# A macaron layer on one NeuronCore: stored first FFN, transposed expert outputs, paired remainders and no GpSimd drain

## The chip, the cores and the metric

The kernel is one program on 1 core of a Trainium2 chip. Its engines are TensorE (PE), VectorE (DVE), ScalarE (ACT), GpSimd (POOL) and SyncE (SP), which here only issues DMAs. The metric is the device time of one execution in microseconds (us); the median of several runs is compared.

## What is computed

The input x is 4 x 512 tokens of 128 values, in float32. The layer is half an FFN, attention, and half an FFN again, each on the layer-normed x and added to it:

```python
x = x + 0.5 * _L0_ffn_ref(_layernorm(x, axis=-1), gate_w, w1, b1, w2, b2)
x = x + _L0_attn_ref(_layernorm(x, axis=-1), Wq, bq, Wk, bk, Wv, bv, Wo, bo)
x = x + 0.5 * _L0_ffn_ref(_layernorm(x, axis=-1), gate_w, w1, b1, w2, b2)
# inside the FFN: 8 experts, 320 slots each (capacity), DFF = 512
expert_idx = jnp.argmax(probs, axis=-1)
ranks = jnp.cumsum(mask, axis=0) - 1.0
keep = (ranks < capacity) * mask
h = jax.nn.relu(jnp.einsum('ecd,edh->ech', dispatch, w1) + b1[:, None, :])
expert_out = jnp.einsum('ech,ehd->ecd', h, w2) + b2[:, None, :]
ans = jnp.einsum('tec,ecd->td', combine_weights, expert_out)
```

Each token goes to one expert at most, weighted by its probability; a token whose rank in its expert is 320 or more goes to none. The attention has 16 heads of 64 values, is causal, and has a tanh on q, k, v and on its result.

## The kernel before

Every engine has its own instruction stream, written out by hand, and streams meet only in semaphores. So the order of the code within an engine's function is the order of its work.

**Routing.** The 2,048 tokens are 16 tiles of 128. For the first FFN they come in three groups (FIRST: tiles 0 to 3, 4 to 7, 8 to 15). VectorE normalises a group (ln_stats, ln_scale, ln_apply; the power -0.5 in between is GpSimd's, inv_std), TensorE transposes it (turn_first) and computes the logits (logits), ScalarE copies and exponentiates, VectorE picks the expert (choose), TensorE counts ranks (rank_tokens), and VectorE turns them into slot numbers idx (take_ranks, place). GpSimd then scatters each tile of rows to its slots in DRAM (dispatch, L322). A row of 130 values is the token, its number (NUM) and its weight (WT, half the probability). Slots that no token takes were filled before with zeros and a token number out of bounds (L245).

**Experts.** The function experts(phase) stands once in each engine's stream and runs for phase 0 (first FFN) and phase 1 (second). Per expert e:
- SyncE loads its 320 rows into XE in two DMAs (L240, 256 rows; L241, the last 64) and reloads W1 and W2, which are double-buffered.
- TensorE transposes the rows (tokens, L556 to L559) and multiplies with W1 (hidden, L568: 4 matmuls of 320 columns, into 4 PSUM banks). Then come the outputs (L580): the hidden values are the stationary operand and W2 moves, 3 blocks of slots x 4 matmuls of 128 columns.
- ScalarE applies bias and relu (L416).
- VectorE copies the transposed tokens from PSUM (L906), in phase 0 splits a part of the attention weights in two (L931, L933), multiplies b2 by the token weights (weigh_bias, L914), and forms Y = outputs x weight + that bias (L925).
- GpSimd scatters Y to the token rows with three indirect DMAs that add in DRAM (L333): to xmid in phase 0, which SyncE has filled with a copy of x (L264), and to the output in phase 1. It issues an expert's DMAs once its Y is ready (y_ready).

TensorE's order is hidden(e+1), tokens(e+2), outputs(e). After phase 0 SyncE waits for the last scatters (scattered_by) and loads xmid back as X (L279); x_stats begins the attention's layer norm with it. A power-of-two scale for the split weights needs a maximum over all partitions, GpSimd's partition_all_reduce (L347); VectorE's five steps on it (L991 to L995) stand ahead of experts(0).

**keep_busy** lets TensorE run matmuls without use while it waits.

**The end.** All streams run in one nc.Block, which ends with a drain of each engine and a barrier. In the profile these stand under L89.

The kernel's own lines for the outputs and their scatter:

```python
last = mm(ybank[0:m, P * j:P * j + P], hT[e % 2][:, ft, P * j:P * j + m], W2[e % 2][:, ft, :],
          start=ft == 0, stop=ft == FT - 1)
...
pool.indirect_dma_start(rows, bass.IndirectOffsetOnAxis(ap=XE[e][0:m, j, NUM:WT].bitcast(U32), axis=0),
                        Y[e % 2][0:m, j, :], None, bounds_check=NTOK - 1, oob_is_err=False,
                        compute_op=ALU.add).then_inc(y_sc[e % 2], 16)
```

## Time and profile before

| | us |
|---|---|
| median of 3 runs | 506.69 (506.02 to 507.67) |
| the profiled execution | 505.59 |
| its span | 503.7 |
| busy: PE, DVE, ACT, POOL | 412.0, 313.9, 236.6, 237.9 |
| first FFN: first dispatch to the last scatter's end | 20.7 to 108.5 |
| attention, with the second routing | 112.8 to 434.1 |
| second FFN: first load to the last scatter's end | 435.4 to 496.8 |

The profile is of one execution. The timeline has each instruction with its start and its duration in us, and behind them, in brackets, how long its engine idled before it and what ended that. The chain of waits goes back from the last instruction through what released each step. "issue" is time in which an engine waited for nothing that the profile shows. A q behind an engine's name is its sequencer, which issues ahead of the engine.

### The profile page before, as it was taken

How to read it: one execution, taken by the hardware profiler on the slowest of the kernel's cores; microseconds unless marked ns; L12 is line 12 of the kernel's file. 1: busy time of each engine (PE TensorE's matmuls, PEld its weight loads, DVE VectorE, ACT ScalarE, POOL GpSimd, SP SyncE). 2: the span in 40 equal slices, each digit the busy share in tenths (PEclk: the TensorE clock that was granted, in tenths of full speed). 3: DMA queues.
4: the chain of work that ended last, by engine and by line, in shares of the span. 5: the costliest groups of instructions: out<-in, count | busy, mean ns of one | idle time of the engine just before them, and what ended most of it. 6: DMA issues, size and time to landing. Idle time of an engine off the chain costs nothing.

```text
span 503.7 us, 11592 instructions
## 1 busy us (share of the span) xinstructions
PE 412.0 (82%) x4779; PEld 316.4 (63%) x4779; DVE 313.9 (62%) x794; ACT 236.6 (47%) x345; POOL 237.9 (47%) x181
## 2 busy tenths in 40 slices
PE   2752999706999999999999989999979885699960
PEld 1611687503677888687887668876768753268750
DVE  6981255635599877389898288897498855023330
ACT  1100433102867778477776458775567611053310
POOL 6472088851453453254443465342544430317783
PEclk9995899956999999999999989999999998699995
DMA  8813355336000000000000000000000000245531
GB/s 268 314 52 100 88 110 105 43 72 217 1 3 1 3 1 3 1 23 3 3 1 3 17 28 1 3 3 1 22 23 3 1 24 22 72 117 114 100 49 12
DMA packets 29660, 25.54 MB, mean 51 GB/s; under 512 B 3706, under 2 KB 26261, under 8 KB 29336
## 3 DMA queue, kind: packets, MB, share of 16 engines
q1 hardware_dynamic: 20976, 17.91, 12.0%
q0 software_dynamic: 6912, 4.23, 6.2%
q10 hardware_dynamic: 1720, 2.66, 1.5%
q8 instruction: 38, 0.62, 0.5%
q14 instruction: 14, 0.11, 0.1%
HBM read 16.86 MB, written 9.51 MB: 52 GB/s over the span
## 4 chain that ended last, share of the span: by engine, by line
PE 42%; DVE 24%; POOL 15%; issue 13%; DMA 3%; ACT 1%; POOLq 1%; SPq 0%; DVEq 0%
DVE Pl L1045 7%; PE sc L685 7%; DVE Ph L1040 6%; POOL xmid L333 5%; PE pj L654 5%; POOL out L333 5%; PE tT L734 4%; PE cx L717 4%; POOL disp L322 3%; PE cx L719 3%; PE cx L718 3%; PE pj L664 3%; PE tT L528 3%; PE sc L568 3%; PE pj L685 2%
## 5 line engine op out<-in xcount | busy, mean ns | idle before, releaser
L685 PE MATMUL sc<-Tq,Tk 64*128 64x128 f32 (+2 forms) x640 | 78.6, 345 | 0.0
L416 ACT ACTIVATE hT<-sc,RT 128x320 f32<-128x320 f32 x64 | 33.8, 528 | 90.4 <-PE sc L568 90.0
L717 PE MATMUL cx<-Vh,Ph 128*128 128x65 f16 x640 | 65.5, 195 | 12.2 <-DVE Pl L1045 6.3
L717 PEld LDWEIGHTS cx<-Vh,Ph 128*128 128x128 f16 x640 | 58.5, 97 | 18.3 <-DVE cn L1054 5.6
L685 PEld LDWEIGHTS sc<-Tq,Tk 64*128 64x128 f32 x640 | 62.3, 187 | 11.6
L1040 DVE CAST Ph<-Pf 128x1024 f16<-128x1024 f32 (+1 forms) x48 | 49.7, 1036 | 31.4 <-ACT Pf L475 31.2
L718 PE MATMUL cx<-Vl,Ph 128*128 128x64 f16 x640 | 65.2, 193 | 0.0
L719 PE MATMUL cx<-Vh,Pl 128*128 128x65 f16 x640 | 65.0, 193 | 0.0
L718 PEld LDWEIGHTS cx<-Vl,Ph 128*128 128x128 f16 x640 | 58.9, 99 | 0.3
L719 PEld LDWEIGHTS cx<-Vh,Pl 128*128 128x128 f16 x640 | 59.0, 98 | 0.0
L351 POOL TENSOR_TENSOR Vl<-Tv,Vh 128x512 f16<-128x512 f32 x16 | 19.2, 1198 | 74.1 <-ACT Vh L467 74.1
L333 POOL DMA_INDIRECT xmid<-Y,XE x24 | 39.6, 1649 | 22.1 <-DVE Y L925 15.3
L333 POOL DMA_INDIRECT out<-Y,XE x24 | 36.5, 1523 | 26.2 <-DVE Y L925 17.9
L580 PE MATMUL pj<-W,hT 128*128 128x128 f32 (+1 forms) x384 | 48.8, 280 | 0.0
L1040 DVE CAST Ph<-Wf 128x1024 f16<-128x1024 f32 (+1 forms) x48 | 42.6, 887 | 5.8 <-ACT Wf L475 5.8
L322 POOL DMA_INDIRECT disp<-XN,idx x32 | 32.6, 1020 | 28.1 <-DVE idx L898 14.4
L568 PE MATMUL sc<-xeT,W 128*128 128x320 f32 x128 | 42.2, 477 | 4.3 <-DVE xeT L906 3.0
L580 PEld LDWEIGHTS pj<-W,hT 128*128 128x128 f32 (+1 forms) x384 | 43.5, 173 | 3.4 <-issue 0.3
L351 POOL TENSOR_TENSOR Pl<-Wf,Ph 128x1024 f16<-128x1024 f32 x16 | 34.9, 2179 | 19.8 <-DVE Ph L1040 19.8
L351 POOL TENSOR_TENSOR Pl<-Pf,Ph 128x1024 f16<-128x1024 f32 x16 | 34.4, 2152 | 16.7 <-DVE Ph L1040 16.5
L523 PE MATMUL cx<-lower,onesb 128*128 128x512 bf16 x58 | 19.8, 515 | 26.5 <-DVE ve L839 17.4
L475 ACT ACTIVATE Wf<-sc,pshift 128x1024 f32<-128x1024 f32 x32 | 35.7, 1115 | 10.3 <-PE sc L685 7.6
(190 smaller groups left out, 1021.4 us busy)
## 6 DMA issues: line engine op xcount, KB each, us to landing
W<-in_L_ffn_w SPq DMA_DIRECT2D x32, 256.0 KB, 2.7
disp<-empty SPq DMA_DIRECT2D x2, 1300.0 KB, 7.7
XE<-disp SPq DMA_DIRECT2D x16, 130.0 KB, 2.4
X<-xmid SPq DMA_DIRECT2D x4, 256.0 KB, 4.1
out<-X SPq DMA_DIRECT2D x4, 256.0 KB, 2.3
XE<-disp SPq DMA_DIRECT2D x16, 32.5 KB, 2.3
X<-in_L_attn_states SPq DMA_DIRECT2D x2, 256.0 KB, 3.3
X<-in_L_attn_states SPq DMA_DIRECT2D x1, 512.0 KB, 7.3
```

Source lines behind the costliest of these rows:

```text
L322: pool.indirect_dma_start(disp[phase], bass.IndirectOffsetOnAxis(ap=idx[:, first_tile + t:first_tile + t + 1], axis=0), XN[:, first_tile + ...
L333: pool.indirect_dma_start(rows, bass.IndirectOffsetOnAxis(ap=XE[e][0:m, j, NUM:WT].bitcast(U32), axis=0), Y[e % 2][0:m, j, :], None, bound ...
L351: pool.tensor_tensor(dst, src, hi, ALU.subtract).then_inc(done, 1)
L475: act.activation(Pf[u][:, :, at], source, ACT.Exp, scale=0.125, bias=pshift[:]).then_inc(S["exp_done"], 1)
L568: mm(hbank[ft][:, 0:CAP], W1[e % 2][:, P * ft:P * ft + P], xeT[:], start=True, stop=True).then_inc(S["h_ps"], 1)
L580: last = mm(ybank[0:m, P * j:P * j + P], hT[e % 2][:, ft, P * j:P * j + m], W2[e % 2][:, ft, :], start=ft == 0, stop=ft == FT - 1)
L685: m = mm(score_bank(h, c)[:, o + x:o + y], Tk[u][half(h), q:q + P], Tq[u][half(h), q + x:q + y], start=False, stop=last and (c, h) != (2, 0))
L717: mm(cx[:, o:o + HD + 1], Ph[u][:, h, a:a + P], Vh[u][:, kt, h, :], start=kt == 0, stop=False)
L718: mm(cx[:, o:o + HD], Ph[u][:, h, a:a + P], Vl[u][:, kt, h, :], start=False, stop=False)
L719: last = mm(cx[:, o:o + HD + 1], Pl[u][:, h, a:a + P], Vh[u][:, kt, h, :], start=False, stop=kt == qt)
L1040: dve.tensor_copy(Ph[u][:, :, at], Pf[u][:, :, at]).then_inc(S["p_hi"], 1)
L1045: dve.tensor_tensor(Pl[u][:, :, at], Pf[u][:, :, at], Ph[u][:, :, at], ALU.subtract).then_inc(S["p_lo_v"], 1)
```

## The change

- First FFN: Y is stored plainly (no addition in DRAM) to a new tensor ytok, which is filled with zeros from SBUF before. After the FFN it is loaded as G, and VectorE adds G to X ahead of each group's statistics. X itself stays in SBUF.
- Expert outputs: W2 is the stationary operand and the 320 slots move, so they come out transposed, [128 values, 320 slots], in 4 matmuls. ScalarE adds b2 as a bias per partition (add_bias, into YT). TensorE transposes YT back (turn_back, into cx), and VectorE multiplies by the weight. The bias products on VectorE and the broadcast load of b2 (512 KB) go; b2 comes as 8 more rows of a small load.
- The last 64 slots of two experts (2k, 2k+1) share one tile XR of 128 rows, loaded with the even expert, transposed once, turned back and scattered once with the odd one: 5 indirect DMAs for two experts instead of 6.
- Orders: VectorE places group 0 before it normalises group 2; its five scale steps move behind the tokens of experts 0 and 1; TensorE and ScalarE follow suit; at the end of the experts, outputs(6) goes ahead of hidden(7).

TensorE in the first FFN, around outputs(0), before (tT holds transposed tokens, sc the hidden layer, pj0 and pj1 the outputs):

```order
L568 MATMUL sc<-xeT,W1_1 128x320 [waits h_ready] x3
L556 MATMUL tT<-identf,XE2 128x128 [waits xe_in2]
L557 MATMUL tT<-identf,XE2 128x128
L559 MATMUL tT<-identf,XE2 128x64
L580 MATMUL pj0<-W2_0,hT0 128x128 [waits h_ready,w2_in0]
L580 MATMUL pj0<-W2_0,hT0 128x128 [waits h_ready] x3
L580 MATMUL pj0<-W2_0,hT0 128x128 x4
L580 MATMUL pj0<-W2_0,hT0 64x128 x4
L568 MATMUL sc<-xeT,W1_0 128x320 [waits h_ready,xe_ready,w1_in0]
```

And with the change (cx holds outputs turned back):

```order
L586 MATMUL tT<-identf,XR1 128x128 [waits xr_in1]
L605 MATMUL pj0<-hT0,W2_0 128x320 [waits h_ready,w2_in0]
L605 MATMUL pj0<-hT0,W2_0 128x320 [waits h_ready] x3
L596 MATMUL sc<-xeT0,W1_0 128x320 [waits h_ready,xe_ready,w1_in0]
L596 MATMUL sc<-xeT0,W1_0 128x320 [waits h_ready] x3
L616 MATMUL cx<-identf,YT0 128x128 [waits yt_ready]
L616 MATMUL cx<-identf,YT0 128x128
L583 MATMUL tT<-identf,XE3 128x128 [waits xe_in3]
L583 MATMUL tT<-identf,XE3 128x128
L605 MATMUL pj1<-hT1,W2_1 128x320 [waits h_ready,w2_in1]
```

Twelve matmuls of 128 columns became four of 320, and the way back of an expert's outputs stands behind the next hidden layer.

VectorE in the first routing, behind choose(0), before (ra, rb and rstd belong to ln_scale):

```order
L871 TENSOR_TENSOR mask<-ms,m 128x32 [waits route_step]
L847 TENSOR_TENSOR ra<-r 128x8 [waits rs_pow]
L848 SCALAR_TENSOR_TENSOR rb<-ra,ve 128x8 [waits scale_step]
L849 SCALAR_TENSOR_TENSOR rstd<-rb,r 128x8 [waits scale_step]
L855 TENSOR_SCALAR XN<-X,mv,rstd 128x128 [waits scale_step]
L855 TENSOR_SCALAR XN<-X,mv,rstd 128x128 x7
L878 TENSOR_TENSOR bases<-ebase,mask 128x32 [waits mask_ready]
```

And with the change:

```order
L912 TENSOR_TENSOR mask<-ms,m 128x32 [waits route_step]
L888 TENSOR_TENSOR ra<-r 128x4 [waits rs_pow]
...
L896 TENSOR_SCALAR XN<-X,mv,rstd 128x128 x3
L919 TENSOR_TENSOR bases<-ebase,mask 128x32 [waits mask_ready]
...
L939 TENSOR_TENSOR idx<-sk,tok 128x4 [waits route_step]
L888 TENSOR_TENSOR ra<-r 128x8 [waits rs_pow]
```

Group 1's four tiles are normalised behind choose(0) now, and the eight tiles of group 2 only behind place(0).

TensorE at the end of the experts, with the change:

```order
L605 MATMUL pj<-hT,W_0 128x320 [waits h_ready,yt_ready,w2_in0]
L605 MATMUL pj<-hT,W_0 128x320 [waits h_ready] x3
L616 MATMUL cx<-identf,YT 128x128 [waits y_ready,yt_ready]
L616 MATMUL cx<-identf,YT 128x128 x2
L596 MATMUL sc<-xeT,W_1 128x320 [waits h_ready,xe_ready,w1_in1]
L596 MATMUL sc<-xeT,W_1 128x320 [waits h_ready] x3
L616 MATMUL cx<-identf,YT 128x128 [waits y_ready,yt_ready]
```

Here expert 5's outputs are turned back behind outputs(6), and expert 6's behind hidden(7); before, hidden(7) stood ahead of outputs(6), and nothing was turned.

The core of the diff:

```diff
-        block = ctx.enter_context(nc.Block())
+        block = ctx.enter_context(nc.Block(no_gpsimd_drain=True))
...
-                sp.dma_start(XE[e][:, 0:2, :], d[e * CAP:e * CAP + 2 * P, :].rearrange("(p j) d -> p j d", j=2)).then_inc(xe_in[e], 16)
-                sp.dma_start(XE[e][0:CAP - 2 * P, 2, :], d[e * CAP + 2 * P:(e + 1) * CAP, :]).then_inc(xe_in[e], 16)
+                sp.dma_start(XE[e][:], d[e * CAP:e * CAP + MAIN, :].rearrange("(p j) d -> p j d", j=2)).then_inc(xe_in[e], 16)
+                if e % 2 == 0:
+                    for h in range(2):
+                        sp.dma_start(XR[e // 2][REST * h:REST * h + REST, :],
+                                     d[(e + h) * CAP + MAIN:(e + h + 1) * CAP, :]).then_inc(xr_in[e // 2], 16)
...
-                    sp.dma_start(xmid.rearrange("(p j) d -> p j d", p=P), x_rows.rearrange("(p j) d -> p j d", p=P)).then_inc(S["rows_kept"], 16)
+                    sp.dma_start(ytok.rearrange("(p j) d -> p j d", p=P), empty[:, 0:NT, 0:P]).then_inc(S["rows_kept"], 16)
...
-                        sp.dma_start(X[:, GT * g:GT * g + GT, :], xmid_v[:, GT * g:GT * g + GT, :]).then_inc(gsem[g], 16)
+                        sp.dma_start(G[:, GT * g:GT * g + GT, :], ytok_v[:, GT * g:GT * g + GT, :]).then_inc(gsem[g], 16)
...
+                    blocks = [(XE[e][:, j, NUM:WT], Y[e % 2][:, j, :]) for j in range(2)]
+                    if e % 2:
+                        blocks.append((XR[e // 2][:, NUM:WT], YR[:]))
+                    for numbers, y in blocks:
+                        pool.indirect_dma_start(rows, bass.IndirectOffsetOnAxis(ap=numbers.bitcast(U32), axis=0),
+                                                y, None, bounds_check=NTOK - 1, oob_is_err=False,
+                                                **({"compute_op": ALU.add} if phase else {})).then_inc(y_sc[e % 2], 16)
...
+                def add_bias(e):
+                    act.wait_ge(S["y_ps"], n0 + e + 1)
+                    o = CAP * (e % 2)
+                    act.activation(YT[e // 2 % 2][:, o:o + CAP], (pj0, pj1)[e % 2][:, 0:CAP], ACT.Identity,
+                                   bias=RT[:, B2_COL + e:B2_COL + e + 1]).then_inc(S["yt_ready"], 1)
...
+                    for ft in range(FT):
+                        pe.wait_ge(S["h_ready"], FT * (n0 + e) + ft + 1)
+                        last = mm((pj0, pj1)[e % 2][:, 0:CAP], W2[e % 2][:, ft, :], hT[e % 2][:, ft, :],
+                                  start=ft == 0, stop=ft == FT - 1)
...
+                def turn_back(e):
+
+                    pe.wait_ge(S["yt_ready"], n0 + e + 1)
+                    if n0 + e:
+                        pe.wait_ge(S["y_ready"], n0 + e)
+                    at = range(MAIN, 2 * CAP, P) if e % 2 else range(0, MAIN, P)
+                    for j, o in enumerate(at):
+                        last = nc.tensor.transpose(cx[:, P * j:P * j + P], YT[e // 2 % 2][:, o:o + P], identf[:])
+                    last.then_inc(S["back_ps"], 1)
...
-                    for j, k in enumerate((P, P, m)):
-                        last = dve.scalar_tensor_tensor(Y[u][0:k, j, :], yb[0:k, P * j:P * j + P], XE[e][0:k, j, WT:ROW],
-                                                        wb[0:k, j, :], ALU.mult, ALU.add)
+                    dve.wait_ge(S["back_ps"], n + 1)
+                    o = P * u
+                    last = dve.tensor_tensor(Y[u][:], cx[:, o:o + MAIN].rearrange("p (j d) -> p j d", d=P),
+                                             XE[e][:, :, WT:ROW].broadcast_to([P, 2, P]), ALU.mult)
+                    if u:
+                        last = dve.tensor_scalar(YR[:], cx[:, 0:P], XR[e // 2][:, WT:ROW], None, ALU.mult)
...
-            dve.wait_ge(S["b2_in"], 16)
-            experts(0)
+            experts(0, lambda: scale_weights(s))
...
+                xg = X[:, GT * g:GT * g + GT, :]
+                dve.tensor_tensor(xg, xg, G[:, GT * g:GT * g + GT, :], ALU.add).then_inc(S["combined"], 1)
+                dve.wait_ge(S["combined"], g + 1)
```

## Rows read from the trace of the kernel before

**Rows 1.** Page, chain that ended last: share of the span by engine and line.
```profile
DVE Pl L1045 7%; PE sc L685 7%; DVE Ph L1040 6%; POOL xmid L333 5%; PE pj L654 5%; POOL out L333 5%; PE tT L734 4%; PE cx L717 4%; POOL disp L322 3%; PE cx L719 3%; PE cx L718 3%; PE pj L664 3%; PE tT L528 3%; PE sc L568 3%; PE pj L685 2%
```
**Rows 2.** Instructions of L89, the block's end: ns min/median/max, first and last start.
```profile
L89 POOLq DRAIN  x1: 13757/13757/13757, 489.7 to 489.7; - x1
L89 SPq COMPARE_BRANCH  x1: 33/33/33, 498.1 to 498.1; - x1
```
**Rows 3.** Timeline, second FFN, TensorE: start, duration, what.
```profile
450.07 2.42 PE L568 MATMUL sc<-xeT,W 128*128 128x320 f32 x8
...
452.32 0.27 PE L556 MATMUL tT<-identf,XE 128*128 128x128 f32 x1
...
452.84 3.07 PE L580 MATMUL pj<-W,hT 128*128 128x128 f32 x24
...
455.84 2.42 PE L568 MATMUL sc<-xeT,W 128*128 128x320 f32 x8
```
**Rows 4.** Timeline, tail of the second FFN: Y of expert 5, GpSimd's last nine.
```profile
479.08 0.86 DVE L925 SCALAR_TENSOR_TENSOR Y<-pj,XE,wb 128x128 f32<-128x128 f32 x3 [1.99 <-issue]
...
480.72 1.57 POOL L333 DMA_INDIRECT out<-Y,XE  x1 [0.60 <-issue]
...
495.41 1.43 POOL L333 DMA_INDIRECT out<-Y,XE  x1 [0.31 <-issue]
```
**Rows 5.** Timeline, GpSimd's first instruction after the first FFN.
```profile
115.59 1.05 POOL L314 TENSOR_TENSOR r<-ve,mhalf 128x4 f32<-128x4 f32 x1 [7.04 <-issue]
```
**Rows 6.** Chain in order of time, there: start, us, what.
```profile
114.42 1.17 issue
```
**Rows 7.** Instructions of L314, GpSimd's sequencer.
```profile
L314 POOLq MODIFY_POOL_CONFIG  x2: 546/546/546, 108.1 to 108.1; - x2
```
**Rows 8.** Timeline, durations of like operations elsewhere.
```profile
100.25 1.22 DVE L1005 TENSOR_TENSOR bvf<-Pf,Ph 128x1024 f32<-128x1024 f32 x1
...
118.43 0.66 PE L528 MATMUL tT<-identf,xa 128*128 128x128 f32 x4 [0.80 <-DVE xa L855]
...
140.20 0.42 DVE L1054 TENSOR_TENSOR cn<-cx,rden 128x256 f32<-128x256 f32 x1
```
**Rows 9.** Timeline, first routing: slot numbers, dispatches, the last logits.
```profile
19.65 0.16 DVE L898 TENSOR_TENSOR idx<-sk,tok 128x4 uint32<-128x4 f32 x1
...
20.75 1.22 POOL L322 DMA_INDIRECT disp<-XN,idx  x1 [5.42 <-issue]
...
21.32 1.85 PE L535 MATMUL sc<-RT,xT 128*128 128x8 f32 x8
...
27.20 0.17 DVE L898 TENSOR_TENSOR idx<-sk,tok 128x8 uint32<-128x8 f32 x1
...
31.15 0.95 POOL L322 DMA_INDIRECT disp<-XN,idx  x1 [0.30 <-issue]
```
**Rows 10.** Timeline, start of the first FFN.
```profile
42.84 0.49 SPq L241 DMA_DIRECT2D XE<-disp  x1
...
45.83 0.37 PE L559 MATMUL tT<-identf,XE 64*128 64x64 f32 x1
...
47.90 0.49 DVE L906 COPY xeT<-tT 128x320 f32<-128x320 f32 x1
...
48.53 4.61 PE L568 MATMUL sc<-xeT,W 128*128 128x320 f32 x8 [2.34 <-DVE xeT L906]
```
**Rows 11.** Groups of GpSimd's indirect DMAs: busy us, mean ns | idle before.
```profile
L333 POOL DMA_INDIRECT xmid<-Y,XE x24 | 39.6, 1649 | 22.1 <-DVE Y L925 15.3 <-issue 6.7
L333 POOL DMA_INDIRECT out<-Y,XE x24 | 36.5, 1523 | 26.2 <-DVE Y L925 17.9 <-issue 8.3
...
L322 POOL DMA_INDIRECT disp<-XN,idx x32 | 32.6, 1020 | 28.1 <-DVE idx L898 14.4 <-issue 13.7
```
**Rows 12.** All of VectorE's waits from 131 to 163 us: total, times, longest.
```profile
DVE Ph L1040 <- ACT Pf L475: 2.0, 2, 1.4
```
**Rows 13.** Window of the second FFN: length, busy (x count) by engine, PEclk, DMA, GB/s.
```profile
451.00:487.20 36.20, 36.14 (x229) 29.04 (x227) 11.97 (x45) 12.57 (x24) 28.43 (x19) 1.00 0.48 95
```

More of the change, by code:

```diff
@@ L102, in macaron @@
         disp = [nc.dram_tensor(f"disp{k}", [SLOTS + NTOK, ROW], F32, kind="Internal").ap() for k in range(2)]
[L103 removed]
+        ytok = nc.dram_tensor("ytok", [NTOK, P], F32, kind="Internal").ap()
         x_v = x_d.rearrange("b s d -> (b s) d").rearrange("(t p) d -> p t d", p=P)
         out_v = out.rearrange("b s d -> (b s) d").rearrange("(t p) d -> p t d", p=P)
[L106 to L107 removed]
+        out_rows = out.rearrange("b s d -> (b s) d")
+        ytok_v = ytok.rearrange("(t p) d -> p t d", p=P)
         X = sb("X", [P, NT, P], F32)
         XN = sb("XN", [P, NT, ROW], F32)
+        G = sb("G", [P, NT, P], F32)
         xa = sb("xa", [P, GT, P], F32)
@@ L207, in macaron @@
         y_sc = [S["y_sc0"], S["y_sc1"]]
-        xe_in = [sem(f"xe_in{v}") for v in range(E)]
+        xe_in = [sem(f"xe_in{e}") for e in range(E)]
+        xr_in = [sem(f"xr_in{k}") for k in range(PAIRS)]
         half = lambda h: slice(HD * h, HD * h + HD)
@@ L325, in experts @@
             def experts(phase):
-                rows, kept = ((xmid, 16), (out_rows, 16 * (NG + 1)))[phase]
+                rows, kept = ((ytok, 16), (out_rows, 16 * (NG + 1)))[phase]
                 pool.wait_ge(S["rows_kept"], kept)
@@ L554, in tokens @@
                 def tokens(e):
-                    pe.wait_ge(xe_in[e], 32 * (phase + 1))
-                    nc.tensor.transpose(tT[:, 0:P], XE[e][:, 0, 0:P], identf[:])
-                    nc.tensor.transpose(tT[:, P:2 * P], XE[e][:, 1, 0:P], identf[:])
-                    m = CAP - 2 * P
-                    nc.tensor.transpose(tT[:, 2 * P:CAP], XE[e][0:m, 2, 0:P], identf[0:m, 0:m]).then_inc(S["xe_ps"], 1)
+                    pe.wait_ge(xe_in[e], 16 * (phase + 1))
+                    for j in range(2):
+                        last = nc.tensor.transpose(tT[:, P * j:P * j + P], XE[e][:, j, 0:P], identf[:])
+                    if e % 2 == 0:
+                        pe.wait_ge(xr_in[e // 2], 32 * (phase + 1))
+                        last = nc.tensor.transpose(tT[:, MAIN:MAIN + P], XR[e // 2][:, 0:P], identf[:])
+                    last.then_inc(S["xe_ps"], 1)
                 def hidden(e):
@@ L586, in experts @@
                 tokens(1)
-                for e in range(E):
-                    if e + 1 < E:
-                        hidden(e + 1)
-                    if e + 2 < E:
-                        tokens(e + 2)
-                    outputs(e)
+                for e in range(E - 2):
+                    hidden(e + 1)
+                    if e:
+                        turn_back(e - 1)
+                    tokens(e + 2)
+                    outputs(e)
+                outputs(E - 2)
+                turn_back(E - 3)
+                hidden(E - 1)
+                turn_back(E - 2)
+                outputs(E - 1)
+                turn_back(E - 1)
             pe.wait_ge(S["consts"], 1)
-            pe.wait_ge(S["rows_in"], 80)
+            pe.wait_ge(S["rows_in"], 96)
             nc.tensor.transpose(pj0[:, 0:ROWS], rows[:], identf[0:ROWS, 0:ROWS]).then_inc(S["rt_ps"], 1)
@@ L937, in experts @@
                 tokens(1)
+                if between:
+                    between()
                 for e in range(E):
```

115 lines of the change are left out of this document (54 added, 61 removed).

## Prediction

> **What bounds the kernel now.** I read the chain of waits first. Its largest lines belong to the attention stage, where TensorE and VectorE alternate (Pl, sc, Ph: 20%); GpSimd's scatters of the two FFNs are another tenth (xmid 5%, out 5%) [rows 1], and the change works almost wholly on the FFNs. Then the last line of the program: GpSimd's drain stands there for 13.76 us from 489.7, so to 503.5, while SyncE was through at 498.1 [rows 2]. SyncE's last waits are for the landings of the last scatters, so 5.4 us of the span come after all data are in place.
>
> Then the timeline of the second FFN. TensorE repeats every 5.77 us (hidden layer at 450.07 and at 455.84) without a gap: hidden 2.25, three transposes 0.52, outputs 3.00 [rows 3]. GpSimd needs nearly the same for its three scatters, so neither shows as idle. But when TensorE has no hidden layer left, its experts come every 3 us, and GpSimd is late: its scatters of the last three experts run back to back from 480.72 to 496.84 [rows 4]. The tail is GpSimd's from the moment expert 5's Y is ready (VectorE 479.08 + 0.86 = 479.94). The first FFN is alike: GpSimd's last scatter ends at 108.54; then come its landing, the load of the sums, statistics, and GpSimd's power at 115.59, after 7.04 of idling [rows 5].
>
> **The change, part by part.**
>
> *Exit.* The drain goes and a barrier by semaphores stays. SyncE at 498.1 plus about 0.3 for the barrier events makes 498.4 instead of 503.7: -5.3 [rows 2]. Ends: -5.4, and 0 if something after the program waits instead.
>
> *TensorE's loop.* Outputs become four matmuls of 320 columns, as the hidden layer is: 2.25 instead of 3.00. Token transposes are 2.5 per expert instead of 3; the way back adds 2.5. Four f32 transposes take 0.66 from first start to last end, 0.27 of it the last one, so 0.13 each [rows 8]; with 0.12 for the change of kind (hidden: 8 passes of 0.267 are 2.13, and it takes 2.25) a batch of 2.5 costs 0.45. Sum 2.25 + 2.25 + 0.45 + 0.45 = 5.40 against 5.77. Ends: 5.2 (no cost per change) and 5.6 (0.2 more for two waits).
>
> *ScalarE* gets 0.53 more per expert (12.57 busy for 24 pieces [rows 13]): 2.7 in 5.4, covered. Nothing queued behind its bias waits: the next hidden layer needs 0.5 to fill its first bank. *VectorE* loses three bias products and three multiply-adds (0.86), gets one multiply of 256 columns from PSUM (0.42 by the like-sized row) and, for odd experts, a small one (0.25, an estimate from the same row) [rows 8]. Behind its wait for the turned outputs stands the token copy of the next expert; the multiplies (0.67) and that copy (0.49 and 0.1 for the second piece) must end before a hidden layer 2.7 us later (transposes 0.45, outputs 2.25), so they are covered with 1 us to spare.
>
> *Expert outputs come later in the order.* Y of expert 5 now waits for the turn back behind outputs 6. Second FFN: tokens wait for a third small load. An issue takes SyncE 0.49 [rows 10]; some 0.3 of that shows, since TensorE waited out part of it before, and the second copy costs 0.1; the larger hidden(0) start is 439.9. Two experts later the shorter outputs have won that back: hidden(2) at 449.4 (before 450.07). Then 5 x 5.40 to the end of outputs(5) = 476.4, outputs(6) 2.25, turn back 0.45, VectorE 0.8: Y of expert 5 at 479.9, the same moment as before. What is left for GpSimd is 8 scatters instead of 9, at 1.57 + 0.30 = 1.87 each: 8 x 1.87 - 0.30 = 14.7 instead of 16.1: **-1.4**. The loop's ends move the start by 5 x 0.2: -0.4 to -2.4.
>
> *First FFN, start.* VectorE now places tokens 0 to 3 before it normalises 8 to 15. idx(0) comes at about 18.9 instead of 19.8. But normalising 8 to 15 (2.7) moves behind it, to 21.6, and choosing tokens 4 to 7 ends at 22.8; TensorE ranks them at 23.3 and only then computes the last logits, two groups of 1.8 each, to 27.0, where before they ended at 23.2 (21.32 + 1.85). Choose 1.5 and place 2.5 then give idx(2) at 31.1; before, 27.37, with GpSimd reaching it at 31.15 [rows 9]. GpSimd answers an index 0.9 late (19.81 to 20.75), so it starts at about 31.95: +0.8, ends 0 and +1.5. Against this, the five weight-scale steps no longer stand between the tokens and hidden(0): the copy came only at 47.90, after GpSimd's reduction and these steps, though the transposes ended at 46.20 [rows 10]. With the third small load the copies end at about 48.0: hidden(0) at 48.1 instead of 48.53. The scale is due only at the first weight split, some 8 us later. Both together: -0.4.
>
> *First FFN, loop and tail.* hidden(0) starts at the low clock as before; hidden(1) came 5.75 behind it (54.28) and now comes 5.4 behind, without the third transpose: 53.5. Then 2.25 + 0.5 + 2.25: hidden(2) at 58.5 (60.02 before), outputs(5) end 27.0 later at 85.5, then 2.25 + 0.45 + 0.8: Y of expert 5 at 89.0, first store at 89.9. Eight stores follow. What a plain store costs is not in the trace: the dispatch (plain, no bounds check) takes 0.95 to 1.02 and 0.30 to the next, so about 1.26 [rows 9, 11], the accumulating one with bounds check 1.65 + 0.30 = 1.95 [rows 11]. I take 1.5: the store keeps the bounds check and loses the addition, and I cannot say which of the two is the dearer. Eight x 1.5 - 0.3 gives 101.6 for GpSimd's end against 108.54: -7.0. With 1.26 it is -8.9 (Y of expert 7, ready at 95.0, then nearly binds), with 1.95 -3.4. All but the last eight stores lie under TensorE's loop, 3.75 in 5.4 us.
> The Trainium skill (SBUF — State Buffer, § SBUF: two separate sides) says that GpSimd cannot write DMA descriptors while VectorE holds the port pair they share. The trace has xmid 0.13 above out, with VectorE splitting weights beside it [rows 11]; if that came on top of 1.5, eight stores would end 1.0 later.
>
> *Behind the first FFN.* The fill of ytok replaces a copy of x at the same place in SyncE's queue, 40 us before it is needed. The added X + G for four tiles is half of a 1,024-column addition of 1.22: 0.65 [rows 8]. In the first group it costs nothing: the power at 115.59 came 1.17 after its input [rows 6], waiting for nothing that the profile shows, 7.04 after GpSimd's last DMA, behind a change of GpSimd's configuration issued at 108.1 [rows 5, 7]. I read that as the configuration's time; it moves with GpSimd's end and covers 0.65. Groups 1 and 2 fall into idle time of VectorE. Group 3 is added between 131 and 163 us, where VectorE idles 2.0 in all, at the start [rows 12]: +0.7, ends 0 and 1.5.
>
> **Sum.** -5.3 - 1.4 - 7.0 + 0.7 = -13.0. The profiled execution took 505.59 (span 503.7 and 1.89 around it): 492.6. The median of the runs shown is 1.1 higher, 506.69, so I forecast **493.7**.
>
> **Rivals.**
> 1. *The plain store costs what the accumulate does.* For it: same line, same bounds check; against it: the dispatch at 1.26 moves as many rows. First FFN -3.4 instead of -7.0: 497.3.
> 2. *The drain only moves out of the program.* Then 5.3 reappear in the 1.89 around the span: 499.0. For it: in the drain's 5.4 us after the last landing nothing else runs, so it is the work of closing GpSimd's queue, which someone may have to do. Against: no other engine needed anything at the end. The Trainium skill (Runtime: NRT & Kernel Launch, § The ~15µs preamble/postamble breakdown) has the postamble wait for all engines and reset the DMA rings, which would be a place for it.
> 3. *Stores at 1.26 and a loop at 5.2.* First FFN -8.9 - 1.0, second -2.4: 489.8.
> 4. *Slower than before: TensorE falls to its low level inside the loops.* Each turn back waits for ScalarE and VectorE, and gaps may lower the clock. An expert's hidden layer took 4.61 at the low level and 2.42 at the high one [rows 3, 10]; a whole expert at 1.2 GHz costs 5.4 more. Beyond 2.4 of the 16 experts (13.0 / 5.4) the change loses; four give 515. Against it: the loop has no gap by the sum above, and the clock was 1.00 over the whole loop [rows 13].
> 5. *Almost no change:* rival 2, stores at 1.95, and a loop that stays at 5.8, together. A loop at 5.8 loses 5 x 0.4 in each FFN: -0 + 0.6 - 1.4 + 0.7 = -0.1, so 506.6.
>
> **Chances.** Forecast (491 to 495.5) 0.50, rival 1 0.17, rival 2 0.10, rival 3 0.16, rival 4 0.04, rival 5 0.03. The range 489.0 to 499.5 leaves out rivals 4 and 5, half of 2 and a little of 3: about 0.15. A measurement of this kernel tells a change of 0.3% (1.5 us) from none. Faster 0.93, within 0.3% 0.03, slower 0.04.
>
> **What the changed profile would show.** Exit: no GpSimd drain, SyncE's last event within 0.5 us of the last landing, and still about 1.9 outside the span. Loop: hidden layers 5.4 apart, clock 1.00. Tails: eight GpSimd DMAs back to back behind expert 5's Y, 1.87 apart in the second FFN, 1.3 to 1.95 in the first. Start: GpSimd's third dispatch group about 0.8 later than 31.15. First power about 7 us after GpSimd's last store. The forecast is wrong if the loop is not near 5.4, if Y of expert 5 is late by more than 1 us in either FFN, or if the 5 us at the exit come back elsewhere.

## The result, and the profile after

| | before | after |
|---|---|---|
| median | 505.9 (503.7 to 508.2, 10 runs) | 487.36 (483.57 to 489.08, 9 runs) |
| the profiled execution | 505.59 | 487.21 |
| its span | 503.7 | 485.4 |
| last GpSimd DMA's end to the span's end | 6.86 | 1.96 |
| busy: PE, DVE, ACT, POOL | 412.0, 313.9, 236.6, 237.9 | 397.2, 305.4, 244.7, 214.4 |

The ratio is 0.9636, 95% interval 0.9606 to 0.9665: 3.6% faster, some 18 us. The forecast was 493.7 with a range from 489.0 to 499.5, so the time lies below the range. The direction was right; the gain was larger than forecast. Of the 6.3 us between forecast and measurement, 5.3 are the change itself, 0.8 come from its base (506.69 was the median of three runs, the ten have 505.9), and 0.2 are the difference between medians and profiles.

Where the 18.3 us of the span went, by the milestones of the two profiles, beside the prediction's terms:

| stretch | predicted | measured |
|---|---|---|
| up to the first power behind the first FFN (115.59, now 105.21) | -7.0 | -10.4 |
| from there to the last group of dispatches (429.23, now 420.58) | +0.7 | +1.7 |
| from there to the last scatter's end (496.84, now 483.44) | -1.4 | -4.75 |
| from there to the span's end | -5.3 | -4.9 |

**The exit.** Instructions of the block's end, changed kernel (count, ns min/median/max, first and last start), against [rows 2]:
```profile
L90 SPq EVENT_SEMAPHORE  x2: 17/17/17, 485.2 to 485.4; - x2
...
L90 SPq COMPARE_BRANCH  x1: 38/38/38, 485.0 to 485.0; - x1
```
There is no GpSimd drain, and 0.4 us stand between SyncE's last branch and the end where 5.6 stood. Outside the span are 487.21 - 485.4 = 1.81 us (1.89 before), so nothing came back there.

**TensorE's loop.** Timeline of the second FFN, TensorE, against [rows 3]:
```profile
440.47 2.32 PE L596 MATMUL sc<-xeT,W 128*128 128x320 f32 x8
442.63 0.38 PE L616 MATMUL cx<-identf,YT 128*128 128x128 f32 x2
442.84 0.38 PE L583 MATMUL tT<-identf,XE 128*128 128x128 f32 x2
443.06 2.32 PE L605 MATMUL pj<-hT,W 128*128 128x320 f32 x8
445.22 2.32 PE L596 MATMUL sc<-xeT,W 128*128 128x320 f32 x8
447.37 0.49 PE L616 MATMUL cx<-identf,YT 128*128 128x128 f32 x3
447.70 0.38 PE L583 MATMUL tT<-identf,XE 128*128 128x128 f32 x2
447.92 0.27 PE L586 MATMUL tT<-identf,XR 128*128 128x128 f32 x1
448.03 2.32 PE L605 MATMUL pj<-hT,W 128*128 128x320 f32 x8
```
Read the starts, since a duration runs on into the next row. A hidden layer occupies 442.63 - 440.47 = 2.16, the outputs 2.16, two transposes 0.21 and three 0.33. An expert with four transposes takes 4.75 and one with six 4.96, 4.86 in the mean, in both FFNs. The prediction had 5.40.

**The tails.** GpSimd and VectorE at the end of the second FFN, against [rows 4]:
```profile
467.76 0.34 DVE L966 TENSOR_SCALAR YR<-cx,XR 128x128 f32<-128x128 f32 x1
...
468.88 1.55 POOL L342 DMA_INDIRECT out<-Y,XE  x1 [0.72 <-DVE YR L966]
...
481.89 1.55 POOL L342 DMA_INDIRECT out<-YR,XR  x1 [0.30 <-issue]
```
and at the end of the first, with the power that follows ([rows 5]):
```profile
85.98 1.25 POOL L342 DMA_INDIRECT ytok<-Y,XE  x1 [2.87 <-DVE YR L966]
...
91.42 0.97 POOL L342 DMA_INDIRECT ytok<-Y,XE  x1 [0.30 <-issue]
91.54 0.42 DVE L963 TENSOR_TENSOR Y<-cx,XE 128x256 f32<-128x256 f32 x1 [3.04 <-DMA ytok<-YR,XR]
...
93.00 1.48 POOL L342 DMA_INDIRECT ytok<-Y,XE  x1 [0.61 <-issue]
93.67 1.22 DVE L1047 TENSOR_TENSOR bvf<-Pf,Ph 128x1024 f32<-128x1024 f32 x1
94.78 0.97 POOL L342 DMA_INDIRECT ytok<-Y,XE  x1 [0.30 <-issue]
...
95.65 1.23 DVE L1049 TENSOR_TENSOR Pf<-bvf,Ph 128x1024 f32<-128x1024 f32 x1
96.06 1.66 POOL L342 DMA_INDIRECT ytok<-YR,XR  x1 [0.30 <-issue]
...
101.89 0.69 DVE L1059 TENSOR_TENSOR X<-X,G 128x512 f32<-128x512 f32 x1 [3.20 <-DMA G<-ytok]
...
105.21 1.05 POOL L321 TENSOR_TENSOR r<-ve,mhalf 128x4 f32<-128x4 f32 x1 [7.49 <-issue]
```
In the second FFN eight scatters run back to back, 1.86 apart, as forecast, but behind a Y of expert 5 that is ready at 468.10. In the first FFN the undisturbed store is 0.97 with 0.30 to the next, the dispatch's own duration though the store has a bounds check and the dispatch none: what made [rows 11] dear was the addition (e3). Four of the last eight are stretched (1.02 to 1.66). All four stand beside an instruction of VectorE that reads two SBUF tiles: the weight split WL<-Wf,am,WH, 0.75 from 85.64 on and again from 87.75 on, and the steps bvf<-Pf,Ph and Pf<-bvf,Ph shown here. Stores beside its products from PSUM (91.42) or beside a cast (94.78) take 0.97, and so do, but for 0.02, those in the loop that begin ahead of a weight split (76.27). The groups of GpSimd's DMAs (busy us, mean ns | idle before), against [rows 11]:
```profile
L342 POOL DMA_INDIRECT out<-Y,XE x16 | 24.9, 1559 | 25.7 <-DVE Y L963 19.4 <-issue 3.3 <-DVE YR L966 2.9
L342 POOL DMA_INDIRECT ytok<-Y,XE x16 | 17.1, 1071 | 26.7 <-DVE Y L963 15.9 <-DVE YR L966 7.8 <-issue 3.0
```
**The starts.** First routing and start of the first FFN, against [rows 9, 10]:
```profile
20.29 1.28 POOL L329 DMA_INDIRECT disp<-XN,idx  x1 [5.42 <-issue]
...
31.98 0.96 POOL L329 DMA_INDIRECT disp<-XN,idx  x1 [0.87 <-DVE idx L939]
...
45.19 0.69 PE L583 MATMUL tT<-identf,XE 128*128 128x128 f32 x2 [5.40 <-DMA XE<-disp]
...
47.50 4.58 PE L596 MATMUL sc<-xeT,W 128*128 128x320 f32 x8 [0.81 <-DVE xeT L951]
```
GpSimd's third group is 0.83 later than before, as forecast; hidden(0) is 1.0 earlier where 0.4 was forecast.

### The profile page after: what moved, and what is told of

Its sections match the earlier page's. It is cut to its first block, busy times and chain, and to the rows that moved or that the text cites. A ratio compares the mean times of both kernels' runs of the same rounds, so it can differ in the third digit from the quotient of the medians.

```text
span 485.4 us, 11094 instructions
## 1 busy us (share of the span) xinstructions
PE 397.2 (82%) x4555; PEld 297.0 (61%) x4555; DVE 305.4 (63%) x734; ACT 244.7 (50%) x361; POOL 214.4 (44%) x173
## 3 DMA queue, kind: packets, MB, share of 16 engines
q1 hardware_dynamic: 23008, 17.91, 12.6%
## 4 chain that ended last, share of the span: by engine, by line
PE 51%; DVE 26%; issue 8%; POOL 7%; DMA 4%; ACT 1%; ACTq 1%; SPq 0%; DVEq 0%; POOLq 0%
DVE Pl L1090 8%; PE sc L726 7%; DVE Ph L1085 7%; PE sc L596 6%; PE pj L695 5%; PE tT L775 4%; PE pj L605 4%; PE cx L758 4%; POOL out L342 4%; PE cx L760 3%; PE cx L759 3%; PE pj L705 3%; PE tT L554 3%; POOL disp L329 2%; PE pj L726 2%
## 5 line engine op out<-in xcount | busy, mean ns | idle before, releaser
L1085 DVE CAST Ph<-Wf 128x1024 f16<-128x1024 f32 (+1 forms) x48 | 45.5, 948 | 5.8 <-ACT Wf L501 5.8
L596 PE MATMUL sc<-xeT,W 128*128 128x320 f32 x128 | 41.2, 468 | 2.7 <-DVE xeT L951 1.6
L479 ACT ACTIVATE Tk<-pj,RT,am 128x512 f32<-128x512 f32 x32 | 24.9, 778 | 32.5 <-PE pj L695 32.5
L1090 DVE TENSOR_TENSOR Pl<-Pf,Ph 128x1024 f16<-128x1024 f32 (+1 forms) x32 | 39.0, 1220 | 0.6
L963 DVE TENSOR_TENSOR Y<-cx,XE 128x256 f32<-128x256 f32 x16 | 6.8, 424 | 51.0 <-PE cx L616 40.5
L726 PE MATMUL pj<-Tq,Tk 64*128 64x128 f32 x256 | 38.8, 272 | 0.0
```

The source lines that it names most:

```text
L479: act.activation(Tk[u][:], pj1[:], ACT.Tanh, bias=RT[:, BK_COL + r:BK_COL + r + 1], scale=unscale).then_inc(S["tk"], 1)
L596: mm(hbank[ft][:, 0:CAP], W1[e % 2][:, P * ft:P * ft + P], xeT[e % 2][:], start=True, stop=True).then_inc(S["h_ps"], 1)
L726: m = mm(score_bank(h, c)[:, o + x:o + y], Tk[u][half(h), q:q + P], Tq[u][half(h), q + x:q + y], start=False, stop=last and (c, h) != (2, 0))
L1085: dve.tensor_copy(Ph[u][:, :, at], Pf[u][:, :, at]).then_inc(S["p_hi"], 1)
L1090: dve.tensor_tensor(Pl[u][:, :, at], Pf[u][:, :, at], Ph[u][:, :, at], ALU.subtract).then_inc(S["p_lo_v"], 1)
```

## Experiments

After medians I give distances between milestones in the profiles, since runs of one kernel differ by a few us. **FFN1** is the time of the first power behind the first FFN (105.21 in the changed kernel), **attention** the distance from it to the last dispatch's start (319.24), **FFN2** from there to the last scatter's start (57.44).

**e1, the drain alone.**
```
-        block = ctx.enter_context(nc.Block())
+        block = ctx.enter_context(nc.Block(no_gpsimd_drain=True))
```

> The kernel before with one edit, the block's end without GpSimd's drain. My account of the exit: the last line of the program ends 0.4 us after the last landing instead of 5.7, all inside the span, and the time around the span stays at 1.8 to 1.9. So 505.9 - 5.2 = 500.7, SyncE's last event at about 498.5. Rival: part of the 5 us belongs to closing GpSimd's queue and comes back around the span or at the next execution's start; then the span falls as much and the time stays near 505.9, or falls by less than 4.

Measured: 500.58 (497.93 to 501.94) against 507.1 for the kernel before on the same chip, ratio 0.9856 (0.9801 to 0.991). Block's end:
```profile
L89 SPq COMPARE_BRANCH  x1: 38/38/38, 499.3 to 499.3; - x1
```
The span ends at 499.7, 1.68 after the last scatter's end against 6.86: -5.2, all inside it, with 501.83 - 499.7 = 2.1 around it, where the kernel before has 1.8 to 2.1 on the same chip. The medians differ by 6.5, with an interval of about 4.6 to 10 that holds the 5.2. The exit's term stands, and the rival by which the drain moves outside falls.

**e2, without the drain and with plain stores**, outputs, tiles and routing as before.
```
-                                                compute_op=ALU.add).then_inc(y_sc[e % 2], 16)
+                                                **({"compute_op": ALU.add} if phase else {})).then_inc(y_sc[e % 2], 16)
...
+                dve.tensor_tensor(xg, xg, G[:, GT * g:GT * g + GT, :], ALU.add).then_inc(S["combined"], 1)
```

> The kernel before without the drain, and with the first FFN stored plainly and added on VectorE; expert outputs, tiles and routing as before. Theory A: a plain store costs GpSimd what the dispatch costs (0.97 and 0.30 to the next = 1.27, bounds check or not) against 1.95 for the accumulating one. TensorE's loop stays at 5.77, and the last nine stores take 11.1 instead of 17.2 us behind expert 5's Y: GpSimd's end at 102.4 instead of 108.5, the additions give back 0.9, so 505.9 - 5.2 - 6.1 + 0.9 = 495.5. Rival B: most of what this stage gained in the changed kernel is the transposed form's, and stores at 1.27 only make GpSimd idle, since TensorE's last experts then bind (they come 3.0 us apart, three stores take 3.8): end at 104 to 105, time 498. Rival C: the addition costs nothing and the store stays at 1.9: 501.5.

Measured: 496.38 (496.05 to 498.25), 4.2 below e1. GpSimd near the end of the first FFN:
```profile
93.58 0.86 DVE L926 SCALAR_TENSOR_TENSOR Y<-pj,XE,wb 128x128 f32<-128x128 f32 x3 [2.53 <-issue]
...
95.22 1.26 POOL L334 DMA_INDIRECT ytok<-Y,XE  x1 [1.40 <-DVE Y L926]
...
103.23 0.91 POOL L334 DMA_INDIRECT ytok<-Y,XE  x1 [0.30 <-issue]
```
GpSimd's end is 104.14, inside rival B's 104 to 105: with a cheap store it catches up and waits for expert 6's Y, so the end hangs on TensorE's last experts and no longer on GpSimd's queue behind expert 5's. The time lies between A's 495.5 and B's 498. Of what the store saves in nine DMAs (6.1), at most 4.3 reach the first power (111.33 against 115.59), and 0.6 of that stood already at hidden(2) (59.4 against 60.02).

**e3, the changed kernel with accumulating scatters in the first FFN.**
```
-                                                **({"compute_op": ALU.add} if phase else {})).then_inc(y_sc[e % 2], 16)
+                                                compute_op=ALU.add).then_inc(y_sc[e % 2], 16)
```

> The changed kernel with accumulating scatters in the first FFN too (onto the zeros of ytok, so the values are the same). Theory: the addition alone makes the GpSimd DMA dear: 1.55 to 1.65 and 0.30 to the next instead of 0.97 and 0.30. Five of them per pair of loops take 9.5 of TensorE's 9.7 us, and the last eight take 15.3 instead of 11.7 behind expert 5's Y: first power 3.5 to 4 us later than 105.2, time 487.4 + 3.7 = 491.1. Rival: the store is cheaper for another reason (its target, the free queue at its landing), and the time stays within 1 us of 487.4.

Measured: 492.31 (489.0 to 493.13). The undisturbed DMA onto ytok is 1.55 again, FFN1 108.81, which is +3.6. It is the addition that costs, 0.58 per DMA, and nothing else about the target.

**e4, without the shared tile.** Loads, transposes, products and stores of the last 64 slots per expert:
```
-                        last = nc.tensor.transpose(tT[:, MAIN:MAIN + P], XR[e // 2][:, 0:P], identf[:])
+                    last = nc.tensor.transpose(tT[:, MAIN:CAP], XR[e][:, 0:P], identf[0:REST, 0:REST])
...
+                    last = nc.tensor.transpose(cx[0:REST, MAIN:MAIN + P], YT[e % 2][:, MAIN:CAP], identf[:])
```

> The changed kernel without the shared tile: the last 64 slots of each expert have their own load, transposes of 64 rows and columns, copy, product and store (three GpSimd DMAs per expert instead of 2.5). Theory: what made TensorE's loop 4.86 us instead of my 5.40 is that 128-wide transposes cost 0.11 each and that the pieces of 64 rows or columns, each with an unexplained 0.17 of idling in the weight load's row, are gone; here both come back, so the loop of the first FFN is 2.15 + 2.15 + 6 x 0.11 + 2 x 0.17 = 5.30, expert 5's Y is 2.2 later than 85.2. In the second FFN GpSimd binds with three scatters at 1.86: 24 x 1.86 - 0.3 = 44.3 behind 444.5 gives 488.8 instead of 483.4. Time 487.4 + 5.4 + 2.2 = 495.0. Rival: a piece of 64 costs no more than its passes, the loop is 4.96, and the time is 487.4 + 5.4 + 0.5 = 493.3.

Measured: 494.15 (492.79 to 497.14), midway between the two, so the loop has to tell them apart. TensorE's timeline in the first FFN, and one row of the weight loads:
```profile
61.76 0.27 PE L610 MATMUL cx<-identf,YT 128*64 128x128 f32 x1
61.87 0.38 PE L578 MATMUL tT<-identf,XE 128*128 128x128 f32 x2
62.19 0.27 PE L580 MATMUL tT<-identf,XR 64*128 64x64 f32 x1
62.39 2.42 PE L599 MATMUL pj<-hT,W 128*128 128x320 f32 x8
64.64 2.32 PE L590 MATMUL sc<-xeT,W 128*128 128x320 f32 x8
...
67.44 0.14 PEld L580 LDWEIGHTS tT<-identf,XR 64*128 64x128 f32 x1 [0.17 <-issue]
```
The loop is 5.25 (hidden at 59.39, 64.64, 69.90): the theory's 5.30, not 4.96. The piece of 64 rows starts 0.32 after the two ahead of it (0.22 elsewhere), lasts 0.20 (0.11), and the outputs behind it take 2.25 (2.16), 0.3 in all; the piece of 64 columns at 61.76 costs 0.11 like any other. So the theory's sum was right and its split was not: it had 0.17 for each of the two pieces. In the weight loads' rows two loads come late: that of the 64-row piece and the first one of the outputs behind it start together with their own matmuls (at 67.44 and at 67.64), where in the changed kernel the first load of a batch starts 0.11 to 0.27 ahead of it (60.06 for 60.17, 62.06 for 62.33). The Trainium skill (TensorE: Matmul & The Clock Gate, § Step-by-step: what each phase is for) has a weight load take its time from the columns, whatever the rows. The load itself does last 0.14 here as others do; what differs is the 0.17 of idling ahead of it, and there the measurement decides. In the second FFN GpSimd binds with three scatters per expert. FFN2 is 60.9 against 57.4.

**e5, the loop of my prediction put back.**
```
+                    for _ in range(5 if e < E - 2 else 0):
+                        nc.tensor.transpose((pj0, pj1)[e % 2][:, 0:P], identf[:], identf[:])
                     for ft in range(FT):
```

> The changed kernel with five spare transposes ahead of the outputs of experts 0 to 5 in each FFN, 5 x 0.11 = 0.55 each, so that TensorE's loop is 5.40 as my prediction had it. Theory: the mis-sized loop is most of the miss. Expert 5's Y comes 6 x 0.55 = 3.3 later in both FFNs and GpSimd's last eight DMAs follow it, so the first power comes at 108.5 instead of 105.2, the second FFN's last scatter 3.3 later against its last dispatch (66.2 instead of 62.9), time 487.4 + 6.6 = 494.0. Rival: GpSimd, busy almost without a gap in the second FFN, sets its end and the loop does not: then only the first FFN moves, 490.7.

Measured: 495.2 (493.14 to 496.43). From hidden(2) to expert 5's Y the first FFN took 87.94 - 57.58 = 30.4 us, where the changed kernel has 85.21 - 57.58 = 27.6 and the prediction had 30.5:
```profile
57.58 2.32 PE L596 MATMUL sc<-xeT,W 128*128 128x320 f32 x8
...
87.60 0.34 DVE L968 TENSOR_SCALAR YR<-cx,XR 128x128 f32<-128x128 f32 x1
```
FFN1 is 107.81, +2.6, and FFN2 60.9, +3.5. Both FFNs follow the loop, the second too, though in the changed kernel GpSimd has hardly a gap there. Together they are 6.1 of the 7.8 between the medians; in this profile attention took 2.4 more as well (321.7), with a start at the low clock (e10). The rival with 490.7 falls.

**e6 and e7, more filler ahead of the FFNs**, and in e7 in the small gaps too.
```
-            keep_busy(15)
+            keep_busy(30)
...
+            keep_busy(12)
             pe.wait_ge(S["nearly"], 2)
-            keep_busy(16)
+            keep_busy(24)
...
                 tokens(0)
+                keep_busy(3)
                 hidden(0)
                 tokens(1)
+                keep_busy(2)
```

> The changed kernel with more filler matmuls ahead of each FFN: 30 instead of 15 ahead of the first, 12 and 24 instead of 16 ahead of the second. In the changed kernel's profile hidden(0) took 4.58 at a granted clock of 0.50 in the first FFN and 3.99 in the second, where later ones take 2.3. Theory A: the idle stretch ahead of the tokens brings the clock down, so filling it gives 2.3 + 0.3 in the first and 1.7 + 0.2 in the second FFN: 487.4 - 4.5 = 482.9. Theory B: the short gaps between the tokens and hidden(0) are enough to bring it down (in the second FFN the granted clock fell from 1.00 to 0.50 at 430 to 434 right behind 6.2 us of filler): no gain, 487.4. A third way: the fillers outlast the arrival of the tokens and cost up to 2.

> As the run with more fillers, and three filler matmuls between tokens(0) and hidden(0) and two between tokens(1) and hidden(1), so that TensorE has hardly a gap up to the loop. Theory A (idle stretches decide): the clock stays at 1.00 and the time is 482.9 or up to 0.5 above it for the fillers. Theory B (short gaps decide): here it is 482.9 and without the small fillers 487.4. Theory C: the clock falls whatever TensorE does there: 487.4 to 488.5 in both.

Measured: 487.46 (483.87 to 489.06) and 486.83 (484.57 to 488.96): no difference from 487.36 that can be told. The windows of e7 at the start of the first FFN (length, busy and count of PE, PEld, DVE, ACT, POOL, then the granted clock):
```profile
42.00:46.00 4.00, 2.42 (x12) 0.89 (x9) 0.00 (x0) 0.00 (x0) 0.00 (x0) 1.00 0.31 70
...
48.00:50.00 2.00, 2.00 (x5) 1.32 (x4) 0.00 (x0) 0.71 (x2) 0.00 (x0) 0.50 0.55 159
```
The clock fell to its low level (0.50, 1.2 GHz) while TensorE was busy, behind 1.32 us of idling up to 45.30 and two gaps of 0.43 and 0.16, and hidden(0) took 3.94. In the second FFN of the same profile it stayed at 1.00 behind 1.49 us of idling and gaps of 0.40 and 0.16:
```profile
430.30 0.44 PE L583 MATMUL tT<-identf,XE 128*128 128x128 f32 x2 [1.49 <-DMA XE<-disp]
...
432.27 2.39 PE L596 MATMUL sc<-xeT,W 128*128 128x320 f32 x8 [0.16 <-DVE xeT L954]
```
There FFN2 is 55.8 instead of 57.4. But attention took 321.5 in that profile instead of 319.2, by the clock of its start (e10). Neither A, B nor C holds in both places.

**e8, the old order of the first routing**, on VectorE, TensorE and ScalarE.
```
             first_stats(2)
+            first_apply(1)
...
-            first_apply(1)
-            first_place(0)
             first_apply(2)
+            first_place(0)
```

> The changed kernel with the order of work of the kernel before in the first routing, on VectorE, TensorE and ScalarE. Theory, as in the prediction: the new order makes GpSimd's third dispatch group 0.8 later, so here it starts at 31.15 instead of 31.98, the tokens come 0.8 earlier and the time is 487.4 - 0.8 = 486.6. Rival: the earlier start of GpSimd's first group is worth something elsewhere (the landing of the dispatches), and the old order gives nothing or costs up to 0.8: 487.4 to 488.2. The trace tells it: the time of the first token transpose.

Measured: 486.77 (485.16 to 487.62). The first token transpose starts at 44.08 instead of 45.19: the new order costs 1.1 there, the sign as predicted. But TensorE's filler comes earlier too, the clock stayed at 0.50 up to 54 and beyond, and hidden(1) ran slowly:
```profile
51.83 4.36 PE L596 MATMUL sc<-xeT,W 128*128 128x320 f32 x8 [0.56 <-issue]
```
FFN1 is 105.57 against 105.21. The 1.1 were won and lost again. By the medians nothing can be told.

**e9, without X + G**: this kernel leaves the first FFN's result out of its output.
```
-                dve.tensor_tensor(xg, xg, G[:, GT * g:GT * g + GT, :], ALU.add).then_inc(S["combined"], 1)
-                dve.wait_ge(S["combined"], g + 1)
```

> The changed kernel without X + G: the first FFN's result is left out of the residual, everything else (fill, stores, loads of G, waits) stays. Theory: the additions cost 0.7 to 1.7 in the attention stage. From the first power to the last dispatch the changed kernel's profile shows 319.2 us and the one before 317.5, but that distance also depends on the granted clock at the stage's start; here it is 1 us shorter than 319.2 at a like clock, and the time 486.5. Rival: the additions are covered (VectorE idles elsewhere) and the 1.7 was the clock: no change, 487.4 and 319 us at a like clock.

Measured: 484.1 (482.13 to 488.7), ratio to before 0.9563 (0.9518 to 0.9608). Attention is 319.1, with a start at the low clock up to 121, 15 us behind the first power; the profiles with a like start (e3, e4, e5, e7, e11: low for 14 to 15 us behind it) have 320.9 to 321.7. So the additions cost 1.8 to 2.6 there, by single profiles. A second pair, e1 without additions and e2 with them, also has like starts (low for the last time up to 12 us behind the first power) and 317.5 and 318.7: 1.2. The theory had 0.7 to 1.7, its rival none. In the changed kernel the second addition stands in VectorE's queue ahead of that group's statistics, and the fourth takes 1.61 instead of 0.69. In every profile that has it, it takes 1.61 or 1.62, and GpSimd's Vl starts 0.5 ahead of it:
```profile
109.84 0.69 DVE L1073 TENSOR_TENSOR XL<-tT,XH 128x512 f16<-128x512 f32 x1 [1.83 <-ACT XH L456]
110.44 0.68 DVE L1059 TENSOR_TENSOR X<-X,G 128x512 f32<-128x512 f32 x1
...
133.82 1.57 POOL L360 TENSOR_TENSOR Vl<-Tv,Vh 128x512 f16<-128x512 f32 x1 [2.71 <-ACT Vh L493]
...
134.32 1.61 DVE L1059 TENSOR_TENSOR X<-X,G 128x512 f32<-128x512 f32 x1
```
Ahead of the first power no cost of the first addition shows. GpSimd waits 7.19 there in e9, and 7.04 and 7.71 in the kernel before and e1, which have no addition either; with it the wait is 6.91 to 7.90.

**e10, filler between the first FFN and attention.**
```
+            pe.wait_ge(S["y_ready"], E)
+            keep_busy(50)
             pe.wait_ge(S["var_ready"], NS + 1)
             keep_busy(7)
```

> The changed kernel with 50 filler matmuls between the first FFN and the attention stage, where TensorE idles 14.08 us up to 104.17 and then works at a granted clock of 0.50 up to 113 (in other profiles of this study up to 123). Theory: the idle stretch brings the clock down, and the attention stage's start pays for it: with the filler the projections and filler from 104 to 113 run at 1.00, worth 2 to 3 us: 484.9. Rival: that start is bound by VectorE and ScalarE, and TensorE's clock there costs below 0.5: 487.4.

Measured: 486.29 (485.56 to 488.62). Windows of the changed kernel, and then of e3 as one of the slow starts:
```profile
94.00:104.00 10.00, 0.00 (x0) 0.00 (x0) 6.51 (x18) 0.00 (x0) 3.11 (x3) 0.50 0.43 123
104.00:112.00 8.00, 5.61 (x15) 2.12 (x16) 3.83 (x15) 0.60 (x1) 1.05 (x1) 0.50 0.79 292
```
```profile
108.00:122.00 14.00, 11.14 (x39) 4.98 (x40) 7.93 (x40) 3.62 (x5) 2.06 (x2) 0.50 0.45 168
```
and of e10:
```profile
94.00:104.00 10.00, 10.00 (x45) 4.44 (x44) 6.19 (x18) 0.00 (x0) 2.68 (x3) 0.94 0.47 136
104.00:112.00 8.00, 5.38 (x20) 1.83 (x17) 4.30 (x20) 1.38 (x3) 1.75 (x2) 0.81 0.75 278
```
Attention is 318.8: 0.4 less than in the changed kernel's profile, whose own start was at the low clock for only 9 us, and 2.0 to 2.9 less than in the five profiles where it lasted longer. The three profiles whose low stretch ended 8 us behind the first power (the changed kernel, e6, e8) have 319.2 to 319.3, so the distance goes with the length of that stretch. The median moved by 1.1 us, which four runs do not settle; the theory's 484.9 was not reached.

**e11, four Y buffers and two YR.**
```
-        Y = [sb(f"Y{u}", [P, 2, P], F32) for u in range(2)]
-        YR = sb("YR", [P, P], F32)
+        Y = [sb(f"Y{u}", [P, 2, P], F32) for u in range(4)]
+        YR = [sb(f"YR{u}", [P, P], F32) for u in range(2)]
```

> The changed kernel with four Y buffers instead of two and two YR instead of one. In the changed kernel's profile VectorE waits 3.04 at 91.54 for the landing of expert 5's last store before it writes expert 7's. Theory: GpSimd's queue hides it but for 0.6 of idling at 93.00, so the first FFN ends 0.6 earlier and the second, where GpSimd has no gap, not at all: 486.8. Rival: the late products also stretch the stores beside them (1.25 to 1.66 instead of 0.97), and with the products done earlier the stores run at 1.27 apart: GpSimd's last eight take 10 instead of 11.7, 485.8.

Measured: 487.06 (485.71 to 488.22). VectorE's wait of 3.04 is gone, and the last eight stores take 11.75 us as before (11.74), since two of them now run fully beside VectorE's steps bvf and Pf and are stretched further:
```profile
92.18 1.68 POOL L342 DMA_INDIRECT ytok<-Y,XE  x1 [0.30 <-issue]
94.16 1.68 POOL L342 DMA_INDIRECT ytok<-Y,XE  x1 [0.30 <-issue]
```
Both theories miss. The wait cost nothing, since in these two profiles the stores lose as much beside VectorE's work as they gain by starting earlier.

**e12, the useful ones together**: e7, e8, e10 and e11.

> All that looked useful at once: the changed kernel with the fillers around the tokens in both FFNs, the filler ahead of the attention stage, the larger buffers, and the routing order of before. By the profiles each is worth: routing 1.1 (tokens at 44.1 instead of 45.2), fillers of the first FFN 0.9, of the second 1.7, ahead of attention 2.5, buffers 0.6: 487.4 - 6.8 = 480.6. Rival: a clock kept up in one place falls in another, so that the sum of fillers gives nothing, as the runs with fillers in the FFNs alone gave 487.5 and 486.8: then only 1.7 of it stands, 485.7.

Measured: 483.18 (482.79 to 486.35), mean clock 0.974 in the profile instead of 0.947, ratio to before 0.9579 (0.954 to 0.9618). By the medians it is 4.2 us below the changed kernel; the two intervals against before overlap a little, and the two were not timed side by side. Between theory (480.6) and rival (485.7). FFN2 is 56.1, attention 317.3; the first FFN's clock fell again (0.50 at 44 to 50).

## Why the prediction was wrong, step by step

- **Exit, -5.3: right** (-4.9 by the two profiles, -5.2 in e1). The chance of 0.10 that it moves outside went to a case that did not come. The Trainium skill (Runtime: NRT & Kernel Launch, § The ~15µs preamble/postamble breakdown) has the postamble reset the rings; the 1.8 to 2.1 us around the span do not show the drain's 5 us there.
- **TensorE's loop, 5.40: the step that failed.** It measured 4.86, below the prediction's end of 5.2. The step priced a transpose at 0.13 and each change between transposes and matmuls at 0.12. A transpose takes 0.11, a change nothing, and a hidden layer 2.16. The 0.12 was read out of hidden's 2.25 against eight passes of 0.267; e4 shows where part of it came from: a piece of 64 rows is slower, and so are the matmuls behind it. The weight loads of before had it, in rows that I had not shown:
```profile
65.79 1.91 PEld L568 LDWEIGHTS sc<-xeT,W 128*128 128x128 f32 x8 [0.17 <-issue]
...
68.36 0.14 PEld L559 LDWEIGHTS tT<-identf,XE 64*128 64x128 f32 x1 [0.17 <-issue]
```
  The second is the 64-row transpose, the first the hidden layer behind the outputs' 64-column piece (why that one too, where a 64-column transpose in e4 did nothing, was not tried apart, so for that one the odd shape is argued and not shown). The pairing, which I had counted as half a transpose less, removed both. From hidden(2) to expert 5's Y this was 2.9 us in each FFN (27.6 for 30.5), 5.7 of the miss. e5 put 0.55 per expert back, and the time went to 495.2.
- **Second FFN, -1.4: wrong by that same term** (-4.75). "The same moment as before" for expert 5's Y failed with the loop. Eight scatters at 1.86 and hidden(2)'s start (0.3 off) were right.
- **Store, 1.5: mis-sized, and covered by a second error, which is luck.** Undisturbed it is 1.27 with its gap, but the last eight took 11.74, which is 1.5 each after all, since four of them are stretched by 1.5 in all beside VectorE's work and one waits 0.3 longer. So the stretch from expert 5's Y to GpSimd's end came out at 12.5 against 12.6. The stretched stores stand beside instructions of VectorE that read two SBUF tiles, and others beside products from PSUM and a cast keep their 0.97. The Trainium skill (SBUF — State Buffer, § SBUF: two separate sides) lets GpSimd's descriptor writing wait for VectorE; the stretched stores agree, at a price 0.5 above what the prediction gave that rule (1.0), and beside the cast no waiting shows. That GpSimd and VectorE meet at that port was not isolated.
- **Start of the first FFN, -0.4: right in its parts, off by 0.6.** The new routing costs 0.8 at GpSimd's third group, the cheaper start wins more than it loses. The clock then blurs the term: across the profiles hidden(0) took 3.9 to 4.6 in the first FFN and hidden(1) 2.4 to 4.4, by the level that each had.
- **Additions, +0.7: too small.** The stretch gained 1.7 with a favourable clock; e9 gives 1.8 to 2.6, and e2 against e1 1.2. The idle time that was to take groups 1 and 2 lies in VectorE's queue ahead of where the sums stand, not behind; each of these two additions delays its own group's statistics by its 0.69. And the one of group 3 was sized at 0.65 from a row with no computation of GpSimd beside it; beside one it takes 1.61. That the first one costs nothing was not contradicted: the power's wait of 7.49, 0.45 longer than before, lies within the spread of that wait with and without additions (e9).
- **Rivals.** The third (stores at 1.26 and a loop at 5.2, 489.8) was nearest and went the right way with too little. The slower case did not come: the clock was 1.00 throughout the loop.

The sum of the errors: loop -5.7, starts of the two FFNs -1.2 (hidden(0) of the first 0.6, hidden(2) 0.3 in each), tails -0.25, attention +1.0, the wait ahead of the first power +0.45, exit +0.4: together -5.3, which is 18.3 less 13.0. The range failed since the loop's lower end, 5.2, kept the transposes at 0.13 and the hidden layer at 2.25, where the passes alone gave less.
